# Cross attention of a decoder kernel: one table of slots over all sequences, and a 16-bit cast moved from GpSimd to ScalarE

## The chip, the cores and the metric

The kernel runs on one core of one Trainium2 chip. The metric is device time in microseconds from start to end of the program on that core. Engines by the names of the profile: PE is TensorE (PEld its weight loads), DVE VectorE, ACT ScalarE, POOL GpSimd, SP SyncE, which here issues DMAs.

## The reference

Six stages work on x of shape (8, 256, 256): gated linear attention, cross attention, experts, rotary attention, memory readout, routed feed-forward, each followed by adding the input and a layer norm. The change is in the second:

```python
q = (x @ Wq + bq).reshape(b, s, 16, 128).transpose(0, 2, 1, 3)
k = (ctx @ Wk + bk).reshape(b, 1601, 4, 128).transpose(0, 2, 1, 3)
v = (ctx @ Wv + bv).reshape(b, 1601, 4, 128).transpose(0, 2, 1, 3)
k, v = repeat(k, 4), repeat(v, 4)
q, k = rmsnorm(q, qn_w), rmsnorm(k, kn_w)
scores = einsum('bhsd,bhed->bhse', q, k) / sqrt(128) + mask
out = einsum('bhse,bhed->bhsd', softmax(scores), v)
x = layernorm(x + out.transpose(0, 2, 1, 3).reshape(b, s, 2048) @ Wo)
```

## The kernel before

Everything that TensorE multiplies in cross_stage is split into two 16-bit parts (hi, lo); a product is three matmuls: hi x hi, hi x lo, lo x hi. A sequence has 256 rows in 2 tiles of 128; with 16 heads that makes 32 "heads" n of 128 rows each, and 8 units (4 heads with one K group). The context has 1601 rows in 13 tiles of 128, the last of 65, and in 4 chunks c of up to 512.

One sequence is one pass of a hardware loop (Fori) on each engine. Its first part walks through 21 units, 13 of K and 8 of Q: PE projects (L776), DVE adds the bias (L1065), ACT squares (L946), DVE sums (L1092), POOL takes the power -1/2 (L724) and scales (L729), PE turns the result (L798), ACT and DVE take its hi and lo parts (L957/L960, L1083/L1086). K units also bring a V tile (L949, L1099). ACT and DVE split the context first (L929, L1029), into buffers that overlie those of the probabilities, so only when the sequence before has been mixed.

The second part runs over the heads, each in 4 slots j. Scores of head n + 2 go to PSUM chunk by chunk (L810); DVE adds the mask, writes them to SBUF and takes the maximum (L1042), then one reduction and one shift (L1047, L1049). ACT takes the exponential of head n + 1 in two pieces, of 1024 and 577 columns (L966). The probabilities are turned in two ways. For the first 8 tiles POOL casts them to 16 bits (L746) and takes the rest (L748), and SP issues two transposing DMAs (L687, L691). The other 5 tiles PE turns in slots 2 and 3 (L829); ACT copies the hi part (L992), DVE takes the lo part (L1110), and two PSUM banks serve in turn. PE mixes pairs of heads with V (L856); the sums' reciprocals are spread (L1118, L1119, L839, L974), DVE divides (L1126), ACT and POOL split (L980, L736), PE multiplies with Wo (L868). After the last pair DVE adds the residual (L1146), and the layer norm is done early in the next pass.

The order on each engine is the order of the code; engines are tied by semaphores, in the loop against values of a register. All six stages follow each other with barriers between them.

## Time and profile before

| | us |
|---|---|
| median of 3 runs | 3312.99 (3308.9 to 3315.35) |
| the profiled execution | 3306.42 |
| its span | 3304.7 |
| granted TensorE clock, mean | 0.954 |
| PE busy | 2913.0 (88%) |
| DVE busy | 2385.2 (72%) |
| ACT busy | 1801.4 (55%) |
| POOL busy | 1770.9 (54%) |
| cross attention, first load issued to last store issued | 152.9 to 2177.1 |

A busy share is an average over stages with different limits. Start lengths of neighbouring operations overlap in the records by about 0.1 us (a 512-column matmul is shown with 0.38 us and the next starts 0.215 us after it), so the pace is read from starts, not from lengths. "Idle before, <-X" names what the engine waited for last.

### The profile page before, as it was taken

The numbers are of one execution on the slowest core, as the hardware profiler recorded it, in microseconds if no ns is written. First come the engines' busy times: TensorE is split into PE (matmuls) and PEld (weight loads), VectorE is DVE, ScalarE is ACT, GpSimd is POOL, SyncE is SP. The second block draws the span as 40 slices with busy tenths as digits, with TensorE's granted clock in tenths as the row PEclk, the third lists the DMA queues.
The fourth block names the chain that finished last, engine by engine and source line by source line (L and its number), as shares of the span: only waits on it lengthen the run. The fifth ranks groups of instructions, "written<-read, shape, count | busy, mean of one in ns | idle before, by whom it ended". The sixth has DMA issues, their size and how long they took to land. (4 is left out here: it accounts for less than half of the span.)

```text
span 3304.7 us, 70666 instructions
## 1 busy us (share of the span) xinstructions
PE 2913.0 (88%) x21844; PEld 2006.7 (61%) x21844; DVE 2385.2 (72%) x7068; ACT 1801.4 (55%) x4141; POOL 1770.9 (54%) x1531
## 2 busy tenths in 40 slices
PE   7679989989989989989989989959589989977989
PEld 6546746746756756756756756746356666665666
DVE  4487777777777777777777777746688888875646
ACT  5455545545545545545545545534276767765544
POOL 0056666666656656656656656610255555547720
PEclk9889999999999999999999999979799999998979
DMA  1225615615615625625625615620334444436510
GB/s 42 74 95 94 100 54 91 102 54 90 101 55 90 100 57 89 98 60 88 98 62 86 97 41 84 97 68 30 101 76 78 79 81 87 84 71 203 172 63 26
DMA packets 770206, 274.16 MB, mean 83 GB/s; under 512 B 714608, under 2 KB 762232, under 8 KB 768252
## 3 DMA queue, kind: packets, MB, share of 16 engines
q1 hardware_dynamic: 769790, 269.11, 41.2%
...
## 5 line engine op out<-in xcount | busy, mean ns | idle before, releaser
L1042 DVE CUSTOM_DVE_ANT_0 cross_sc_sb<-ps,cross_mask_sb 128x512 f32<-128x512 f32 (+1 forms) x1024 | 575.9, 572 | 156.2 <-PE ps L810 134.8
L966 ACT ACTIVATE cross_sc_sb<-cross_sc_sb,cross_nmx_sb 128x1024 f32<-128x1024 f32 (+1 forms) x512 | 493.9, 965 | 319.0 <-DVE cross_nmx_sb L1049 319.0
L856 PE MATMUL ps<-cross_pT_sb,cross_v_hi_sb 128*128 128x256 f16 (+1 forms) x3328 | 598.2, 273 | 20.7 <-DVE cross_pT_sb L1110 16.7
L856 PE MATMUL ps<-cross_pT_sb,cross_v_lo_sb 128*128 128x256 f16 (+1 forms) x1664 | 453.2, 272 | 0.0
L856 PEld LDWEIGHTS ps<-cross_pT_sb,cross_v_hi_sb 128*128 128x128 f16 (+1 forms) x3328 | 313.1, 100 | 122.6 <-DVE cross_pT_sb L1110 24.4
L1110 DVE TENSOR_TENSOR cross_pT_sb<-ps,cross_pT_sb 128x512 f16<-128x512 f32 (+1 forms) x512 | 249.4, 487 | 149.1 <-ACT cross_pT_sb L992 149.0
L810 PE MATMUL ps<-cross_kT_hi_sb,cross_qT_hi_sb 128*128 128x512 f16 (+1 forms) x1024 | 345.0, 338 | 9.9 <-DVE cross_mx_sb L1042 9.4
L746 POOL CAST cross_bq_sb<-cross_sc_sb 128x1024 f16<-128x1024 f32 x256 | 265.6, 1037 | 149.4 <-ACT cross_sc_sb L966 149.4
L810 PE MATMUL ps<-cross_kT_lo_sb,cross_qT_hi_sb 128*128 128x512 f16 (+1 forms) x1024 | 345.5, 337 | 0.0
L810 PE MATMUL ps<-cross_kT_hi_sb,cross_qT_lo_sb 128*128 128x512 f16 (+1 forms) x1024 | 343.3, 337 | 0.0
L992 ACT CAST cross_pT_sb<-ps 128x512 f16<-128x512 f32 (+1 forms) x512 | 212.7, 415 | 174.9 <-PE ps L829 174.7
L736 POOL TENSOR_TENSOR cross_raw_sb<-cross_oT_sb,cross_raw_sb 128x256 f16<-128x256 f32 x128 | 85.9, 671 | 367.3 <-ACT cross_raw_sb L980 367.3
L2262 ACT ACTIVATE rotary_sc_sb<-rotary_sc_sb,rotary_nm_sb 128x128 f32<-128x128 f32 (+1 forms) x512 | 228.1, 447 | 99.7 <-DVE rotary_nm_sb L2341 99.5
L946 ACT ACTIVATE cross_sc_sb<-cross_raw_sb 128x512 f32<-128x512 f32 (+1 forms) x168 | 105.9, 630 | 265.1 <-DVE cross_raw_sb L1065 265.1
L829 PE MATMUL ps<-ident,cross_sc_sb 128*128 128x128 f32 (+1 forms) x1280 | 229.6, 277 | 11.0 <-DVE cross_pT_sb L1110 6.3
L829 PEld LDWEIGHTS ps<-ident,cross_sc_sb 128*128 128x128 f32 (+1 forms) x1280 | 159.1, 140 | 111.9 <-DVE cross_pT_sb L1110 67.3
L2067 POOL TENSOR_TENSOR rotary_rot_sb<-rotary_byc_sb,rotary_bys_sb 128x512 f32<-128x512 f32 x80 | 102.8, 1285 | 208.6 <-DVE rotary_bys_sb L2331 208.6
L724 POOL TENSOR_TENSOR cross_rr_sb<-cross_msq_sb,neg_half 128x4 f32<-128x4 f32 x168 | 169.4, 1008 | 74.7 <-DVE cross_msq_sb L1095 52.3
L748 POOL TENSOR_TENSOR cross_xT_sb<-cross_sc_sb,cross_bq_sb 128x1024 f16<-128x1024 f32 x88 | 187.6, 2132 | 7.1
L748 POOL TENSOR_TENSOR cross_bq_sb<-cross_sc_sb,cross_bq_sb 128x1024 f16<-128x1024 f32 x88 | 187.6, 2131 | 7.1
L729 POOL TENSOR_TENSOR cross_sc_sb<-cross_raw_sb,cross_rr_sb 128x512 f32<-128x512 f32 (+1 forms) x168 | 179.2, 1066 | 15.6 <-PE ps L798 3.2
L776 PE MATMUL ps<-cross_wk_hi_sb,cross_pT_sb 128*128 128x512 f16 (+1 forms) x416 | 148.3, 398 | 37.8 <-DVE cross_pT_sb L1029 37.8
...
## 6 DMA issues: line engine op xcount, KB each, us to landing
...
```

What stands on the lines that cost most here:

```text
L724: pool.tensor_tensor(rr[:, j % 3, :], msq[:, j % 2, :], k.neg_half[:, 0:NKV], ALU.pow)\
L729: pool.tensor_tensor(nrm[j % 2][0:m, :].rearrange("p (g d) -> p g d", g=NKV), raw[j % 3][0:m, :].rearrange("p (g d) -> p g d", g=NKV), rr[ ...
L746: pool.tensor_copy(hi, p).then_inc(split_hi, 1)
L748: pool.tensor_tensor(lo, p, hi, ALU.subtract).then_inc(split_lo, 1)
L810: last = pe.matmul(bank(SB[x % 3])[:, 0:w], qT[q][:, u, (n % G) * P:(n % G + 1) * P], kT[kk][:, g, e0:e0 + w], start=q + kk == 0, stop=q == 1)
L829: last = pe.transpose(t_bank(x)[0:rows[e], (e % G) * P:(e % G + 1) * P], sc[n % 3][:, e * P:e * P + rows[e]], ident[:])
L856: last = pe.matmul(bank(OB[m % 2])[:, 0:2 * P], v[vv][0:rows[e], e, g * HD:(g + 1) * HD], pT(m % 2, pp, e)[0:rows[e]].rearrange("p g s -> ...
L966: ins = act.activation(piece, piece, ACT.Exp, bias=nmx[:, n % 3:n % 3 + 1], accum_out=sums[:, n, part:part + 1])
L992: act.copy(pT_p[m % 2][0][0:r, G * j - DT:G * j - DT + ne, n % 2, :], t_bank(t_index[n, j])[0:r, 0:ne * P].rearrange("p (e s) -> p e s", e ...
L1042: dve.tensor_tensor_reduce(sc[n % 3][:, e0:e0 + w], bank(SB[x % 3])[:, 0:w], mask[:, st, e0:e0 + w], 1.0, -3.0e38, ALU.add, ALU.max, mx[:, ...
L1110: dve.tensor_tensor(lo, t_bank(t_index[n, j])[0:r, 0:ne * P].rearrange("p (e s) -> p e s", e=ne), hi, ALU.subtract).then_inc(t_dve, 1)
L2262: last = act.activation(part, part, ACT.Exp, bias=nm[:, m % 4, st:st + 1], scale=-1.0, accum_out=sums[:, n, st:st + 1])
```

## The change

cross_stage is written out over all eight sequences without a loop. A table of slots replaces it: BND = 24 slots precede the first head, and a sequence takes PERIOD = 144 slots, in which the next one's first 24 are contained. Each engine walks through the same slots, and in each does what stands in the tables for it:

```diff
+    BND = 24
+    PERIOD = HEADS * SLOTS - 2 * SLOTS + BND
+    base = lambda i: BND + PERIOD * i
+    FIRST, LAST = -3, base(B - 1) + HEADS * SLOTS + 20
+    mix_tiles = list(range(DT, ET)) + list(range(DT))
...
+    V_SLOTS = (-11, -10, -9, -8, -7, -6, -5, -4, -2, 0, 2, 4, 6)
...
+        h = base(i)
+        for n in range(HEADS):
+            for j in range(SLOTS):
+                scores_at[h + SLOTS * (n - 2) + j] = (i, n, j)
+                if j >= DJ:
+                    probs_at[h + SLOTS * n + j] = (i, n, j)
+            for part in range(2):
+                exp_at[h + SLOTS * (n - 1) + 2 * part] = (i, n, part)
+            split_at[h + SLOTS * n - 3] = (i, n)
+        for m in range(PAIRS):
+            last = m - PAIRS + 2
+            for x in range(PARTS):
+                mix_at[h + PARTS * (m + 1) + x] = (i, m, x)
...
+        for e in range(ET):
+            t = h - BND + e
+            key_at[t], raw_at[t + 1], sum_at[t + 2], scaled_at[t + 2], kturn_at[t + 4] = ((i, "k", e),) * 5
+        for u in range(UNITS):
+            t = h + 16 * u - 24 if u else h - 40 if i else h - 25
+            lags = (1, 3, 7, 11) if u or i else (1, 2, 2, 4)
+            query_at[t] = raw_at[t + lags[0]] = sum_at[t + lags[1]] = scaled_at[t + lags[2]] = \
+                qturn_at[t + lags[3]] = (i, "q", u)
+        for w, t in enumerate(V_SLOTS):
+            v_at[h + t] = (i, mix_tiles[w])
...
```

V's projections lie from 11 slots before a sequence's first head to 6 after it. V, the turns of K, Q and x, the probabilities and the spread sums now share the two banks TB, and K and Q projections share the three banks of the scores; every wait is against a constant:

```diff
-                def bank_read(x):
-
-                    if x >= 2:
-                        n, j = order[x - 2]
-                        if n == "r":
-                            pe.wait_ge(t_act, at(i, T_PS, r_count(j)))
-                        else:
-                            pe.wait_ge(t_dve, at(i, PE_SLOTS * HEADS, d_count(n, j)))
...
+            def bank_read(x):
+                if x >= 2:
+                    if t_order[x - 2][0] == "r":
+                        pe.wait_ge(t_act, x - 1)
+                    else:
+                        pe.wait_ge(t_dve, d_count[x - 2])
...
```

The cast of the probabilities for the DMA turns is ACT's, straight behind the first piece of the exponential; POOL keeps the subtraction:

```diff
-                    pool.tensor_copy(hi, p).then_inc(split_hi, 1)
-                    pool.wait_ge(split_hi, at(i, HEADS, n + 1))
-                    pool.tensor_tensor(lo, p, hi, ALU.subtract).then_inc(split_lo, 1)
...
+            def split(i, n):
+                p, hi, lo = sc[n % 3][:, 0:CUT], stage_hi[n % 3], stage_lo[n % 3]
+                if d_before(i, n):
+                    pool.wait_ge(turned_lo_d[n % 3], d_before(i, n))
+                if i >= 1 and n == 2:
+                    pool.wait_ge(s.xo_stored, 16 * i)
+                pool.wait_ge(split_hi, head(i, n) + 1)
+                pool.tensor_tensor(lo, p, hi, ALU.subtract).then_inc(split_lo, 1)
...
+                    if d_before(i, n):
+                        act.wait_ge(turned_hi_d[n % 3], d_before(i, n))
+                    if i == 0 and n == 0:
+                        act.wait_ge(w_ready, w_index["o", 1] + 1)
+                        act.wait_ge(bias_ps, 1)
+                    act.wait_ge(exp_head, head(i, n) + 1)
+                    act.copy(stage_hi[n % 3], piece).then_inc(split_hi, 1)
```

The maximum is carried from chunk to chunk in its accumulator (L1241 on of the new kernel), so the separate reduction is gone; the context's low part is POOL's, in 8 pieces, and its buffers are its own; context, mask and query bias are loaded in pieces; the layer norm follows its own sequence. K's weights, the first quarter of Q's and the first context chunk are loaded and split ahead of the other weights, each with its own semaphore:

```diff
+            load_x(0)
+            load_w(("q", 0), wq_rows[:, :, group[0]])
+            sp.dma_start(bk_s[:], bk.partition_broadcast(P)).then_inc(small_loaded, 16)
+            sp.dma_start(bv_c[:], bv).then_inc(small_loaded, 16)
+            sp.dma_start(nw[:, 0:1], qn).then_inc(small_loaded, 16)
+            sp.dma_start(nw[:, 1:2], kn).then_inc(small_loaded, 16)
+            load_bq(0)
+            load_w("k", wk.rearrange("(c p) n -> p c n", p=P))
+            for c in range(NC):
+                first_context(c)
+            load_w("v", wv.rearrange("(c p) n -> p c n", p=P))
+            for c in range(NC):
+                load_mask(0, 0, c)
+            load_w(("q", 1), wq_rows[:, :, group[1]])
+            for x in range(2):
+                load_w(("o", x), wo_rows[:, half[x], :])
+            for g in range(2, NKV):
+                load_w(("q", g), wq_rows[:, :, group[g]])
+            load_x(1)
+            load_bq(1)
...
```

ACT's list in the middle of a sequence, before. L966 is the exponential, L980 and L974 output and spread, L992 the copy of turned probabilities:

```order
L966 ACTIVATE cross_sc_sb,cross_sums_sb<-cross_sc_sb,cross_nmx_sb 128x1024
L980 CAST cross_raw_sb<-cross_oT_sb 128x256
L991 REGISTER_ALU
L992 CAST cross_pT_sb<-ps 128x4x128
L973 REGISTER_ALU
L974 COPY cross_raw_sb<-ps 128x256
L966 ACTIVATE cross_sc_sb,cross_sums_sb<-cross_sc_sb,cross_nmx_sb 128x577
L991 REGISTER_ALU
L992 CAST cross_pT_sb<-ps 65x128
```

The same place now (L1090, L1112, L1106, L1073 in that order, and L1099 the cast):

```order
L1090 ACTIVATE cross_sc_sb,cross_sums_sb<-cross_sc_sb,cross_nmx_sb 128x1024
L1099 CAST cross_stage_sb<-cross_sc_sb 128x1024
L1112 CAST cross_oT_hi_sb<-cross_oT_sb 128x256
L1073 CAST cross_pT_sb<-ps 128x4x128
L1106 COPY cross_spread_sb<-ps 128x256
L1090 ACTIVATE cross_sc_sb,cross_sums_sb<-cross_sc_sb,cross_nmx_sb 128x577
L1073 CAST cross_pT_sb<-ps 65x128
```

One instruction came in between the exponential's first piece and the output's hi part, ahead of the copies; the register operations are gone.

PE's list at the end of a sequence before: the last outputs (L868), then the loop's branch, and behind it the first K projection (L776):

```order
L868 MATMUL ps<-cross_wo_lo_sb,cross_raw_sb 128x256
L868 MATMUL ps<-cross_wo_hi_sb,cross_raw_sb 128x256
L764 REGISTER_ALU
L764 COMPARE_AND_BRANCH
L661 UNCONDITIONAL_BRANCH
```

```order
L764 ISA
L776 MATMUL ps<-cross_wk_hi_sb,cross_pT_sb 128x512
L776 MATMUL ps<-cross_wk_lo_sb,cross_pT_sb 128x512
L776 MATMUL ps<-cross_wk_hi_sb,cross_pT_sb 128x512 x2
```

PE's list at such a handover now: K projection (L873), turn of an earlier K tile (L906), mixing of the last pair of the sequence before (L966):

```order
L873 MATMUL ps<-cross_wk_hi_sb,cross_ctx_hi_sb 128x512
L873 MATMUL ps<-cross_wk_lo_sb,cross_ctx_hi_sb 128x512
L873 MATMUL ps<-cross_wk_hi_sb,cross_ctx_lo_sb 128x512
L906 MATMUL ps<-ident,cross_nrm_sb 128x128 x4
L966 MATMUL ps<-cross_pT_sb,cross_v_sb 128x256 x6
L873 MATMUL ps<-cross_wk_hi_sb,cross_ctx_hi_sb 128x512
L873 MATMUL ps<-cross_wk_lo_sb,cross_ctx_hi_sb 128x512
```

Work of two sequences now alternates: six matmuls of a K tile, a turn, one or two tiles of mixing. 13 K projections stand so, one a slot.

POOL's list before, in the second part of a sequence (L746 cast, L748 subtraction, L736 output):

```order
L746 CAST cross_bq_sb<-cross_sc_sb 128x1024
L748 TENSOR_TENSOR cross_xT_sb<-cross_sc_sb,cross_bq_sb 128x1024
L741 REGISTER_ALU
L743 REGISTER_ALU
L746 CAST cross_bq_sb<-cross_sc_sb 128x1024
L748 TENSOR_TENSOR cross_z_sb<-cross_sc_sb,cross_bq_sb 128x1024
L734 REGISTER_ALU
```

POOL's list now at a handover (L822 subtraction, L826 output, L803, L805 and L810 the normalisation of a K tile of the next sequence):

```order
L826 TENSOR_TENSOR cross_oT_lo_sb<-cross_oT_sb,cross_oT_hi_sb 128x256
L822 TENSOR_TENSOR cross_stage_sb<-cross_sc_sb,cross_stage_sb 128x1024
L803 TENSOR_SCALAR cross_rr_sb<-cross_msq_sb 128x4
L805 TENSOR_TENSOR cross_rr_sb<-cross_rr_sb,neg_half 128x4
L810 TENSOR_TENSOR cross_nrm_sb<-cross_sc_sb,cross_rr_sb 128x512
L803 TENSOR_SCALAR cross_rr_sb<-cross_msq_sb 128x4
```

The cast is gone, and the normalisation of K, which had a part of the loop to itself, stands among the subtractions.

## Rows read from the trace of the kernel before

**Rows 1.** The page's block 1: busy us (share of the span) xinstructions.
```profile
PE 2913.0 (88%) x21844; PEld 2006.7 (61%) x21844; DVE 2385.2 (72%) x7068; ACT 1801.4 (55%) x4141; POOL 1770.9 (54%) x1531
```

**Rows 2.** Source line 121, stores: engine, operation, count, ns, first and last start.
```profile
L121 SPq DMA_DIRECT2D rows<-cross_xo_sb x8: 380/396/413, 442.4 to 2177.1; - x8
L121 SPq MOVE rows<-cross_xo_sb x7: 38/38/38, 442.3 to 1938.2; - x7
```

**Rows 3.** Table by stretches: length, busy us by engine, granted clock, DMA share, GB/s.
```profile
740.00:750.00 10.00, 6.58 (x34) 3.66 (x33) 8.01 (x16) 4.90 (x9) 6.58 (x7) 0.88 0.00 1
770.00:910.00 140.00, 138.84 (x1055) 100.16 (x1053) 105.92 (x353) 80.51 (x183) 89.52 (x65) 1.00 0.64 100
920.00:930.00 10.00, 6.26 (x55) 4.93 (x52) 1.12 (x2) 2.23 (x4) 1.34 (x2) 0.92 0.30 114
```

**Rows 4.** Timeline at a handover: start, us, engine, operation [idle before <-releaser].
```profile
930.55 1.23 DVE L1029 TENSOR_TENSOR cross_pT_sb<-cross_ctxT_sb,cross_pT_sb 128x1024 f16<-128x1024 f32 x1 [2.44 <-issue]
931.84 0.61 PE L776 MATMUL ps<-cross_wk_hi_sb,cross_pT_sb 128*128 128x512 f16 x1 [4.53 <-DVE cross_pT_sb L1029]
```

**Rows 5.** Timeline, PE: K projection, transposes of probabilities, mixing.
```profile
210.96 0.38 PE L776 MATMUL ps<-cross_wk_hi_sb,cross_pT_sb 128*128 128x512 f16 x1
211.17 0.38 PE L776 MATMUL ps<-cross_wk_lo_sb,cross_pT_sb 128*128 128x512 f16 x1
...
822.66 0.60 PE L829 MATMUL ps<-ident,cross_sc_sb 128*128 128x128 f32 x4
823.10 0.38 PE L856 MATMUL ps<-cross_pT_sb,cross_v_hi_sb 128*128 128x256 f16 x2
823.32 0.27 PE L856 MATMUL ps<-cross_pT_sb,cross_v_lo_sb 128*128 128x256 f16 x1
```

**Rows 6.** Timeline, DVE: the shifted maximum of two heads, 24 heads apart.
```profile
783.42 0.15 DVE L1049 TENSOR_SCALAR cross_nmx_sb<-cross_mxn_sb 128x1 f32<-128x1 f32 x1
...
912.74 0.15 DVE L1049 TENSOR_SCALAR cross_nmx_sb<-cross_mxn_sb 128x1 f32<-128x1 f32 x1
```

**Rows 7.** Groups by shape, 690 to 939.3 us: count, busy us, mean ns, idle.
```profile
L966 ACT ACTIVATE cross_sc_sb<-cross_sc_sb,cross_nmx_sb 128x1024 f32<-128x1024 f32 x32 | 36.8, 1150 | 39.9 <-DVE cross_nmx_sb L1049 39.9
L992 ACT CAST cross_pT_sb<-ps 128x512 f16<-128x512 f32 x32 | 18.6, 581 | 21.5 <-PE ps L829 21.5
L929 ACT CAST cross_pT_sb<-cross_ctxT_sb 128x1024 f16<-128x1024 f32 x3 | 3.1, 1048 | 2.3 <-issue 2.3
L746 POOL CAST cross_bq_sb<-cross_sc_sb 128x1024 f16<-128x1024 f32 x32 | 33.2, 1038 | 18.5 <-ACT cross_sc_sb L966 18.5
L729 POOL TENSOR_TENSOR cross_sc_sb<-cross_raw_sb,cross_rr_sb 128x512 f32<-128x512 f32 x20 | 21.4, 1069 | 1.7 <-PE ps L798 0.2
L724 POOL TENSOR_TENSOR cross_rr_sb<-cross_msq_sb,neg_half 128x4 f32<-128x4 f32 x21 | 21.2, 1008 | 8.4 <-DVE cross_msq_sb L1095 5.6 <-PE ps L798 2.7
L1065 DVE SCALAR_TENSOR_TENSOR cross_raw_sb<-ps,cross_bk_sb 128x512 f32<-128x512 f32 x12 | 8.2, 687 | 3.0 <-PE ps L776 2.8
L1092 DVE TENSOR_REDUCE cross_msq_sb<-cross_sc_sb 128x4 f32<-128x512 f32 x20 | 13.7, 685 | 2.5 <-ACT cross_sc_sb L946 1.4
```

**Rows 8.** Timeline, ACT and PE: copies and transposes of the probabilities of two heads.
```profile
823.48 0.58 ACT L992 CAST cross_pT_sb<-ps 128x512 f16<-128x512 f32 x1
824.84 0.32 PE L829 MATMUL ps<-ident,cross_sc_sb 128*65 128x128 f32 x1
...
829.52 0.59 ACT L992 CAST cross_pT_sb<-ps 128x512 f16<-128x512 f32 x1 [1.52 <-PE ps L829]
```

**Rows 9.** Source line 1118, the addition of the sums: count, ns least/median/most.
```profile
L1118 DVE TENSOR_TENSOR cross_rsum_sb<-cross_sums_sb x128: 146/983/1151, 264.4 to 2165.2; 128x2 f32<-128x2 f32 x128
```

**Rows 10.** Timeline and source line 829, start of the stage.
```profile
170.66 0.43 DVE L1010 COPY cross_raw_sb<-cross_bv_sb 128x512 f32<-128x512 f32 x1 [21.11 <-DMA cross_nw_sb<-x_kn]
187.33 0.61 PE L776 MATMUL ps<-cross_wk_hi_sb,cross_pT_sb 128*128 128x512 f16 x1 [7.51 <-DVE cross_pT_sb L1029]
L829 PE MATMUL ps<-ident,cross_sc_sb x1280: 272/273/327, 257.1 to 2164.3; 128*128 128x128 f32 x146, 128*65 128x128 f32 x37
```

1166 lines of the change are left out of this document (651 added, 515 removed).

## The prediction

> **What bounds the kernel now.** I read the page's block of busy times first [rows 1]: PE is busy 88% of the span, far ahead of DVE (72%), ACT (55%) and POOL (54%). The change touches only the cross attention, so the next thing is how long that stage is and how it repeats. The stores of its results [rows 2] give both: eight stores, the first at 442.4 us, the seventh at 1938.2, the last at 2177.1. Six gaps in 1495.8 us make a period of 249.3 us for one sequence.
>
> Then the table by stretches of one such period [rows 3]. In the middle (770 to 910 us) PE is busy 138.8 of 140 us at full clock. Where one sequence hands over to the next (920 to 930) it is busy 6.26, with a granted clock of 0.92 and DVE at 1.12; and where the keys are done and the first heads begin (740 to 750) it is 6.58 at 0.88. So inside a period there is one long stretch in which PE is the bound, and two holes where nothing is.
>
> The timeline shows the first hole [rows 4]: PE's first projection of the new sequence starts at 931.84 after 4.53 us of idleness, released by DVE's low part of the context, which itself started only at 930.55 after 2.44 us put down to "issue". The output of one sequence, the loop's end and the splitting of the next context stand in a row.
>
> How much is to be won is worked out from PE's own pitch. Starts of neighbouring matmuls [rows 5] are 0.215 us apart for 512 columns (210.96 to 211.17) and 0.109 for 256 (823.10 to 823.32, two of them); four transposes take 0.44 (822.66 to 823.10), 0.109 each. A head costs more than its columns, since it has three matmuls of 65 columns that are too short to cover the next load of weights, and waits for banks. Its pace is therefore taken whole: DVE's negated maximum is written at 783.42 and, 24 heads on, at 912.74 [rows 6], 5.388 us a head, with all its scores, transposes, mixing and output in it.
>
> One sequence then needs on PE: 32 heads x 5.388 = 172.4 us; K and V of 13 tiles, 12 matmuls each, and Q of 8 units, 6 each, 204 matmuls x 0.2155 = 44.0; 84 + 4 transposes x 0.109 = 9.6. Together 226.0 us. The period is 249.3. The 23.3 us between them are the holes, the low clock in them, and small waits in the projections.
>
> **The change part by part.**
>
> *Overlap over all sequences.* The table of slots puts the K projections of sequence i+1 (24 slots, of 144 in a period) beside the last two heads' transposes and mixing of sequence i, the V projections beside those and the first scores, and a Q unit into every 16th slot. Output, residual and normalisation of i lie behind running matmuls. PE's list is never empty at a handover, so of the 23.3 us all can go that the other engines don't need. What they need, for the 24 slots of the handover:
>
> - PE: 13 K and 9 V projections and one Q (138 x 0.2155 = 29.7), 13 turns and 4 slots of probabilities and 2 spreads (66 x 0.109 = 7.2), 26 tiles of mixing (78 x 0.109 = 8.5), 8 slots of scores (4.1), 4 outputs (2.6): 52 us.
> - DVE: for each K tile a bias add, a sum of squares and a low part at 0.687, 0.685 and about 0.69 [rows 7], 26.8; 9 low parts of V 6.2; the first heads' maxima 5; the rest about 6: 44 us. But in the 8 slots where only K tiles run it is 18.6 against PE's 19.7.
> - POOL: for each K tile 1.008 (power) + 1.069 (scaling) [rows 7] + a small add, which I estimate at 0.15 to 0.25 from DVE's 0.15 for a small operand [rows 6]: 2.3 us; in those same 8 slots 19.2 us against PE's 19.7.
>
> Three engines within 5% of each other in order and with waits do not all reach 100%. I charge 2 us a handover for this. V, K turns and probabilities now share two PSUM banks (before, V had two of its own): a V bank comes back only after ACT's 0.58 and DVE's 0.69 and the hops, about 1.5 us, while PE has only about 1.0 to 1.3 of other work in the three slots with both: 2 us. Sum 4 us.
>
> *The cast on ACT.* POOL loses 32 casts a sequence of 1.038 us, 33.2 us in all [rows 7]; ACT gains 32. Its price on ACT is read from ACT's cast of the same shape out of SBUF, 1.048 us [rows 7], 33.5 us a sequence. Over 16 slots in the middle PE needs 4 x 5.388 + 1.29 + 0.44 = 23.3 us; ACT is busy 80.5 of 140 us there today [rows 3], 58% or 12.4 us of the four heads' 21.6; with 4 x 1.048 for casts and 2 x 0.6 for a Q unit (its squares and its turn, by the copy of 0.581 us [rows 7]) that is 17.8, with a piece of context 18.9. There is room. What can hurt is the place: the cast stands between the first exponential and the copy of transposed probabilities, on which DVE's low part and PE's next transposes hang. In even heads that copy today waits 1.52 us for PE [rows 8], so the cast hides there. In odd heads it starts at 823.48 directly behind the output's cast, and PE's next transpose at 824.84 follows DVE's low part [rows 8]. With the cast, that copy comes about 0.3 us later, less 0.16 to 0.19 for the maximum that no longer needs a reduction of its own: 0.1 to 0.15 us x 16 odd heads, 2 us a sequence. Bounds: 0, and the whole 1.05 in each odd head, 17 us. I take 2, since the row of today shows ACT waiting 39.9 us of a sequence for the negated maximum [rows 7], which is more than the 33.5 added.
>
> *Work moved.* The context's low part goes from DVE to POOL: 8 pieces, 6 of about 1.07 by the scaling row, into slots where POOL is half idle: nothing. The context, mask and bias loads are cut up and threaded between the transposing DMAs on SP; their waits are on work one or two slots back, and the transposes have about 4 us in hand before mixing wants them: nothing. If that cover goes, a late transpose stops PE outright.
>
> DVE's 128x2 addition for the sums shows 983 ns as its median and 146 at the least [rows 9]; it is the one frequent DVE operation here with two operands in SBUF. "SBUF — State Buffer" of the Trainium skill (Who interferes with whom) says that such an instruction shuts out, or is shut out by, a GpSimd instruction that reads SBUF, for that whole instruction. By that rule the addition waits for a POOL subtraction today, and would wait in the handover, where POOL is nearly always busy; two additions there at +0.8 us would make the sum 1.7 us a period worse at most, 12 us in all. Without the rule it is nothing. The range covers it.
>
> So the period is 226.0 + 4 + 2 = 232 us, bounds 226 and 243 (the upper one with 6 for a late cast, and 11 for the handover). Seven periods: 7 x (249.3 - 232) = 121 us less.
>
> *Start.* Today DVE's first operation waits 21.11 us for the last small load behind all weights, and PE's first projection starts at 187.33 [rows 10]. Now K's weights and a quarter of Q's stand in front, and each part has its own wait: about 1.75 MB before the first context piece instead of 5 MB and more; I put the first projection at 166. From there 24 slots: DVE has 44 us plus 12 for the weights' low parts plus 4 for the context, 60; PE 42 plus 7 for the bias product. So the first transposes of probabilities come near 228 instead of 257.1 [rows 10]: 29 us less (bounds 15 and 35).
>
> *End.* Today from that transpose of the last sequence to its store: 2177.1 - 257.1 - 7 x 249.3 = 175 us. Now the heads carry the seven remaining Q units: 32 x 5.388 + 7 x 1.73 + 2 for casts + 4 for the last chain = 190: 15 us more.
>
> Sum: 121 + 29 - 15 = 135 us less. The profiled execution took 3306.4 us (its span 3304.7), so 3171 by it; the median of the runs is 3313, 7 us higher, so 3178. I say 3175.
>
> **The rivals.**
>
> *The pace of a head goes to ACT.* ACT, DVE's maximum and ACT again form a ring: exponential, cast, copies, second exponential, last copy, then low part, maximum, shift. That is ACT's 3.1 us a head of today (12.4 by 4), the cast's 1.05, and about 0.8 for three small DVE operations like the one of 0.15 us in [rows 6] and the hops, an estimate: 4.95 us, below 5.388. If hops and Q units bring it to 5.75, 30 heads x 8 x 0.36 = 86 us come back: 3261. For it: ACT's 18.9 of 23.3 in the busiest slots, and a ring with 0.4 us of slack. Against: 39.9 us of waiting [rows 7].
>
> *The handover is paced by POOL and DVE.* If K slots take 3.1 us instead of 2.5 and the V slots 3.3, a handover costs 10 to 12 more, 7 of them and the first 80: 3255.
>
> *The holes go and no new waits come.* Period 226: 42 us less, 3133.
>
> *Slower.* The cast stands in the open in every head: ACT's copy of the probabilities comes a whole 1.05 us later, the two banks shared by all turns come back that much later, and PE, which has no other list to go to, waits each time: 32 x 8 x 1.05 = 269 us instead of the 16 (8 x 2) charged above: 3175 - 16 + 269 = 3428. It turns the change into a loss from 0.6 us a head on: (135 + 16) / 256. Against it: in even heads the copy waits for PE, not PE for it.
>
> **How the numbers follow.** The forecast (period 229 to 238) 0.68; no new waits 0.06; ACT's pace 0.10; handover 0.08; slower 0.05; no difference or less, for reasons I don't see, 0.03. The range reaches from 3128, the floor, to 3255, where the two middle rivals sit. Two runs of this kernel can be told apart from about 0.2%, some 7 us. Faster 0.92 (the first four), same 0.02, slower 0.06.
>
> **What would show it.** In the profile after: stores of the stage 232 us apart; PE's first K projection near 166; no granted clock below 0.95 between 260 and 2020; nmx to nmx 5.4 to 5.5 us in slots without a Q unit; PE idle before the transposes of odd heads grown by 0.1 to 0.2 us; in the handover POOL above 90% and PE above 93%. Wrong if POOL or ACT shows no idle time over whole heads, if PE waits for a DMA at the mixing of the first eight tiles, or if the handover takes over 65 us.

## The result, and the profile after

The changed kernel took **3367.2 us** (median of 4 runs, 3360.8 to 3372.2) against 3312.6 for the kernel before on the same chip: 54.6 us more, a ratio of 1.0164 with a 95% interval of 1.0143 to 1.0186. The forecast was 3175, with a chance of 0.92 for faster. It was wrong in sign.

Against [rows 1], block 1 of the page of the changed kernel:

```profile
PE 2873.3 (85%) x21844; PEld 1999.4 (59%) x21844; DVE 2263.1 (67%) x6618; ACT 2065.6 (61%) x4399; POOL 1601.5 (48%) x1499
```

POOL has lost 169 us of work and ACT has gained 264, as meant. DVE has lost 122. No engine is fuller than before but ACT, and ACT stands at 61%.

The stage's eight stores, against [rows 2]:

```profile
L751 SPq DMA_DIRECT2D rows<-cross_z_sb x8: 377/377/386, 503.6 to 2238.2; - x8
```

The last one comes 61.1 us later than before (2238.2 against 2177.1), so the whole loss lies in this stage. The first transposes of probabilities of each sequence cut it into three. Those of the first sequence stand at 246.42 (before: 257.1 [rows 10]), those of the eighth at 2030.55:

```profile
246.42 0.60 PE L939 MATMUL ps<-ident,cross_sc_sb 128*128 128x128 f32 x4
...
2030.55 0.60 PE L939 MATMUL ps<-ident,cross_sc_sb 128*128 128x128 f32 x4
```

The start is 10.7 us shorter, seven periods are (2030.55 - 246.42) / 7 = 254.9 us each instead of 249.3, 39.0 us more in all, and from there to the store it is 207.7 instead of 175, 32.7 more. The sum is 61.0, the 61.1 of the stores within rounding.

The table by stretches, against [rows 3] (length, busy us of PE, PEld, DVE, ACT and POOL, granted clock, DMA share, GB/s):

```profile
700.00:710.00 10.00, 7.83 (x50) 4.86 (x49) 6.66 (x12) 4.19 (x8) 8.68 (x11) 1.00 0.06 11
740.00:750.00 10.00, 10.00 (x53) 4.97 (x52) 7.36 (x18) 4.34 (x8) 0.67 (x1) 1.00 0.10 28
770.00:910.00 140.00, 124.66 (x936) 89.28 (x935) 94.53 (x290) 98.63 (x189) 73.38 (x58) 1.00 0.59 111
```

The two holes with their low clock are gone: the granted clock is 1.00 in every one of these stretches, and PE is busy 7.83 of 10 us early in the handover. But the long middle, in which PE was busy 138.84 of 140 us, now has it at 124.66. The change closed the holes between sequences and opened many small ones inside them. What PE waits for over one period (engine, line, who it waits for: us in all, times, longest):

```profile
PE ps L939 <- DVE cross_pT_sb L1221: 21.3, 16, 1.8
PE ps L906 <- POOL cross_nrm_sb L810: 2.3, 4, 0.9
```

That makes sixteen waits of 1.33 us, one in each odd head, ahead of the transposes of probabilities. The timeline shows two places: the start of the stage (170 to 198 us, taken up further down), and one such wait (from 839.29 on). The columns are (start us, us, engine, line, operation, [idle before <-releaser]):

```profile
170.44 0.59 PE L873 MATMUL ps<-cross_wq_hi_sb,cross_xT_sb 128*128 128x512 f16 x1 [11.46 <-DVE cross_xT_sb L1207]
...
172.96 0.63 PE L873 MATMUL ps<-cross_wk_hi_sb,cross_ctx_hi_sb 128*128 128x512 f16 x1
...
183.15 1.23 DVE L1303 SCALAR_TENSOR_TENSOR cross_wv_lo_sb<-cross_sc_sb,cross_wv_hi_sb 128x1024 f16<-128x1024 f32 x1
183.15 1.32 POOL L803 TENSOR_SCALAR cross_rr_sb<-cross_msq_sb 128x4 f32<-128x4 f32 x1
...
194.40 2.29 DVE L1303 SCALAR_TENSOR_TENSOR cross_wo_lo_sb<-cross_pT_sb,cross_wo_hi_sb 128x2048 f16<-128x2048 f32 x1 [1.31 <-ACT cross_wo_hi_sb L1129]
195.14 2.46 POOL L810 TENSOR_TENSOR cross_nrm_sb<-cross_sc_sb,cross_rr_sb 128x512 f32<-128x512 f32 x1
...
839.29 0.15 DVE L1246 TENSOR_SCALAR cross_nmx_sb<-cross_nm_sb 128x1 f32<-128x1 f32 x1
839.48 1.15 ACT L1090 ACTIVATE cross_sc_sb<-cross_sc_sb,cross_nmx_sb 128x1024 f32<-128x1024 f32 x1 [1.21 <-DVE cross_nmx_sb L1246]
839.59 0.60 PE L939 MATMUL ps<-ident,cross_sc_sb 128*128 128x128 f32 x4
840.80 1.04 ACT L1099 CAST cross_stage_sb<-cross_sc_sb 128x1024 f16<-128x1024 f32 x1
841.75 0.40 ACT L1112 CAST cross_oT_hi_sb<-cross_oT_sb 128x256 f16<-128x256 f32 x1
842.06 0.58 ACT L1073 CAST cross_pT_sb<-ps 128x512 f16<-128x512 f32 x1
842.67 0.69 DVE L1221 TENSOR_TENSOR cross_pT_sb<-ps,cross_pT_sb 128x512 f16<-128x512 f32 x1 [1.54 <-ACT cross_pT_sb L1073]
843.51 0.30 PE L939 MATMUL ps<-ident,cross_sc_sb 128*65 128x128 f32 x1 [1.79 <-DVE cross_pT_sb L1221]
...
845.03 0.15 DVE L1246 TENSOR_SCALAR cross_nmx_sb<-cross_nm_sb 128x1 f32<-128x1 f32 x1
```

Read the part from 839.29 on as a ring, a chain of waits that comes back to its own start one head later. The new maximum of a head (L1246) starts the first exponential. Behind it in ACT's list stand the cast (L1099), the output's cast (L1112), and only then the copy of the transposed chunk that PE had finished at about 840.2. DVE's low part follows the copy and gives the PSUM bank back. PE's next transposes need that bank, because the spread transpose (L948) took the other one in between. Behind those transposes stand the last scores, and these give the next maximum. From maximum to maximum it is 5.74 us, and every step of it waits for the one before. In even heads, whose intervals are the longer ones (6.9 to 7.3 us), nothing stands between the transposes but PE's own work, and no wait of PE shows there.

### The profile page after: what moved, and what is told of

Same layout as the page of the kernel before. It is cut to its first block and busy times, and to the rows that moved or that the text cites. A ratio compares the mean times of both kernels' runs of the same rounds, so it can differ in the third digit from the quotient of the medians.

```text
span 3362.6 us, 65322 instructions
## 1 busy us (share of the span) xinstructions
PE 2873.3 (85%) x21844; PEld 1999.4 (59%) x21844; DVE 2263.1 (67%) x6618; ACT 2065.6 (61%) x4399; POOL 1601.5 (48%) x1499
## 5 line engine op out<-in xcount | busy, mean ns | idle before, releaser
L966 PE MATMUL ps<-cross_pT_sb,cross_v_sb 128*128 128x256 f16 (+1 forms) x4992 | 708.7, 273 | 7.9 <-DVE cross_pT_sb L1221 7.9
L1090 ACT ACTIVATE cross_sc_sb<-cross_sc_sb,cross_nmx_sb 128x1024 f32<-128x1024 f32 (+1 forms) x512 | 494.5, 966 | 298.8 <-DVE cross_nmx_sb L1246 298.8
L822 POOL TENSOR_TENSOR cross_stage_sb<-cross_sc_sb,cross_stage_sb 128x1024 f16<-128x1024 f32 x176 | 375.2, 2132 | 581.8 <-ACT cross_stage_sb L1099 581.8
L966 PEld LDWEIGHTS ps<-cross_pT_sb,cross_v_sb 128*128 128x128 f16 (+1 forms) x4992 | 472.8, 98 | 119.8 <-DVE cross_pT_sb L1221 9.2
L1241 DVE CUSTOM_DVE_ANT_0 cross_sc_sb<-ps,cross_mask_sb,cross_nm_sb 128x512 f32<-128x512 f32 (+1 forms) x768 | 453.0, 590 | 101.0 <-PE ps L930 99.7
L822 POOL TENSOR_TENSOR cross_z_sb<-cross_sc_sb,cross_stage_sb 128x1024 f16<-128x1024 f32 x80 | 170.6, 2133 | 245.3 <-ACT cross_stage_sb L1099 245.3
L1099 ACT CAST cross_stage_sb<-cross_sc_sb 128x1024 f16<-128x1024 f32 x256 | 267.6, 1045 | 22.0
L1073 ACT CAST cross_pT_sb<-ps 128x512 f16<-128x512 f32 (+1 forms) x512 | 214.3, 419 | 99.9 <-PE ps L939 99.9
L1241 DVE CUSTOM_DVE_ANT_0 cross_sc_sb<-ps,cross_mask_sb 128x512 f32<-128x512 f32 x256 | 176.6, 690 | 41.3 <-PE ps L930 34.9
L805 POOL TENSOR_TENSOR cross_rr_sb<-cross_rr_sb,neg_half 128x4 f32<-128x4 f32 x168 | 173.2, 1031 | 14.0
L2383 PE MATMUL ps<-ident,rotary_sc_sb 128*128 128x128 f32 x768 | 136.9, 287 | 37.9 <-ACT rotary_sc_sb L2462 19.5
L2541 DVE CUSTOM_DVE_ANT_0 rotary_sc_sb<-ps,rotary_cm_sb 128x128 f32<-128x128 f32 (+1 forms) x512 | 161.1, 352 | 6.8 <-PE ps L2374 5.9
```

The costliest lines, as they stand in the source:

```text
L805: pool.tensor_tensor(rr[0:m, x % 4, :], rr[0:m, x % 4, :], k.neg_half[0:m, 0:NKV], ALU.pow)\
L822: pool.tensor_tensor(lo, p, hi, ALU.subtract).then_inc(split_lo, 1)
L966: last = pe.matmul(ps[:, OB[m % 2], 0:2 * P], v[vv][0:rows[e], e, g * HD:(g + 1) * HD], pT(m % 2, pp, e)[0:rows[e]].rearrange("p g s -> p ...
L1073: act.copy(pT_p[m % 2][0][0:r, G * j - DT:G * j - DT + ne, n % 2, :], t_bank(x)[0:r, 0:ne * P].rearrange("p (e s) -> p e s", e=ne)).then_i ...
L1090: act.activation(piece, piece, ACT.Exp, bias=nmx[:, n % 3:n % 3 + 1], scale=-1.0, accum_out=sums[:, n, part:part + 1]).then_inc(exp_done i ...
L1099: act.copy(stage_hi[n % 3], piece).then_inc(split_hi, 1)
```

## The experiments

All times are medians; the kernel before took 3306.8 to 3310.8 us beside them, against 3312.6 beside the change, so differences from the change itself are good to some 5 us. "Odd interval" and "even interval" are the times from maximum to maximum in the middle of a sequence that end in an odd and in an even head of the order above: 5.74 and 6.9 to 7.3 us in the changed kernel (with the Q unit or its turn in the even one).

### The two halves of the change apart

**Run 1: the new order, with the cast left on POOL** (and with it the waits that stood ahead of it on ACT).

```diff
-                    act.copy(stage_hi[n % 3], piece).then_inc(split_hi, 1)
+                pool.tensor_copy(hi, p).then_inc(split_hi, 1)
```

> The changed kernel with the cast of the probabilities back on POOL, in front of its subtraction; all else as changed. Theory A (the cast lengthens a ring: first exponential, cast, output's cast, copy of the turned probabilities, DVE's low part, the PSUM bank comes back, PE turns the next four slots' last tile, scores of the last chunk, maximum, exponential): pairs of heads go from 12.8 us to about 11.7, 8 x 16 x 1.1 = 140 us less than the changed kernel, so about 3225, and PE's wait for the bank (169 us in 129 odd heads) falls below 30. Theory B (the slot table itself, with V, K and Q turns in the two banks, costs it): 3340 or more, and the wait stays.

Measured 3276.8 us, ratio 0.9905 (0.9888 to 0.9921). **Run 2: the kernel before, with the cast alone moved to ACT**, behind the first exponential.

> The kernel before with the cast alone moved to ACT, in the same place behind the first exponential. Theory A: the ring is the same there, so odd heads slow down by about 1.1 us: 8 x 16 x 1.1 = 140 us more than before, about 3450, with PE waiting some 1.3 us before the last tile's transpose of each odd head. Theory B, and the prediction's own charge of 2 us a sequence: 3313 to 3335.

Measured 3393.7, ratio 1.0265 (1.0239 to 1.0291). So the cast on ACT costs 90 us in the new order (86 by the ratios) and 87 in the old one. The new order alone gains 30, not some 150. The two halves add, and each missed its forecast. That the two costs are alike is in part chance, for they lie in different places: in the old order the odd intervals grow by 0.51 us only (5.34 to 5.85), the even ones shrink by 0.10, and the first three intervals of a sequence grow by 2.6 us together; in the new one the odd intervals grow by 1.15, and the first ones are 1.5 to 4 us shorter with the cast on ACT (below, run 17). What carries the cast's time in the old order was not followed further. Run 1's timeline:

```profile
785.67 0.15 DVE L1245 TENSOR_SCALAR cross_nmx_sb<-cross_nm_sb 128x1 f32<-128x1 f32 x1
...
788.75 0.30 PE L946 MATMUL ps<-ident,cross_sc_sb 128*65 128x128 f32 x1 [0.65 <-DVE cross_pT_sb L1220]
...
790.26 0.15 DVE L1245 TENSOR_SCALAR cross_nmx_sb<-cross_nm_sb 128x1 f32<-128x1 f32 x1
```

The odd interval is 4.59 us, 1.15 less than with the cast, whose length is 1.04. A wait of 0.65 us is left at the same place even without it.

### Is it ACT's load or the cast's place and length?

**Run 3: the cast behind the second exponential** instead of the first (`if part == 1:`).

> The changed kernel with ACT's cast moved behind the second exponential, two slots later; the same work on ACT. Theory A: the ring is 1.05 us shorter, as in the run with POOL's cast: about 3225. A rival, that ACT's load as such paces the heads (it is busy 70 to 75% there): no change from 3367, since the load is the same.

Measured 3476.5, ratio 1.0505 (1.0487 to 1.0523): 109 us worse than the change. The odd intervals did shrink, from 5.74 to 4.90 us, as the theory has it, but the even ones, 6.9 to 7.3 in the change, grew to between 7.6 and 8.5. There the cast now delays ACT's copy of the last chunk, and DVE's last maximum stands behind that chunk's low part:

```profile
842.52 1.03 ACT L1099 CAST cross_stage_sb<-cross_sc_sb 128x1024 f16<-128x1024 f32 x1
...
844.69 0.29 DVE L1221 TENSOR_TENSOR cross_pT_sb<-ps,cross_pT_sb 65x128 f16<-65x128 f32 x1 [1.45 <-ACT cross_pT_sb L1073]
...
846.26 0.15 DVE L1246 TENSOR_SCALAR cross_nmx_sb<-cross_nm_sb 128x1 f32<-128x1 f32 x1
```

ACT's work is the same as in the change, and the time is 109 us apart, so the amount of work on ACT alone does not set the time; its place does.

**Run 4: the dose.** ACT casts columns 0 to 511, POOL the rest.

> The changed kernel with half of the cast's columns (0 to 511) on ACT behind the first exponential and the other half on POOL. If each 0.1 us that stands on ACT behind the first exponential costs 0.1 us of an odd head (theory R, a ring with no slack), the half gives back half of the cast's 87 to 90 us: 3320 to 3330, a pair 12.3 to 12.4. If the cast costs by ACT's load above a threshold (theory L), the half gives nearly all of it back: 3275 to 3290. If what costs is an instruction more on ACT and its wait, not its length, hardly any comes back: 3350 to 3370.

Measured 3319.4, ratio 1.0031 (1.0017 to 1.0044): half of the cast gives back 48 of the 90 us. ACT's half takes 0.62 us instead of 1.04, which is 0.42 less, and the odd interval fell by the same 0.42, to 5.32:

```profile
838.19 0.62 ACT L1104 CAST cross_stage_sb<-cross_sc_sb 128x512 f16<-128x512 f32 x1
```

In odd heads the cast costs microsecond for microsecond. The whole of it gives back less than this ratio promises (90 us for 1.04), since with all of it on POOL the first intervals of a sequence get longer (run 17).

**Run 5: another member of the ring taken out.** The output's cast, 0.40 us, goes from ACT to POOL.

```diff
-                act.copy(oT_p[m % 2][0], oT[:]).then_inc(oT_hi, 1)
+                pool.tensor_copy(oT_p[m % 2][0], oT[:]).then_inc(oT_hi, 1)
```

> The changed kernel, the probabilities' cast on ACT, with one other operation moved: the 0.40 us output cast of a pair (128x256) is done by POOL, just ahead of its low part, instead of by ACT between the exponential's cast and the copy of the second chunk. Theory R: the ring of the odd heads is 0.40 to 0.50 us shorter, so each of the odd intervals falls from 5.74 to 5.25 to 5.35 us: 15 to 16 times 0.45 a sequence, 8 sequences, 50 to 58 us less, 3305 to 3320. Theory L (ACT's load in proportion: 16 x 0.4 = 6.4 us a sequence of the cast's 33.4, whose cost was 87 to 90 us): 17 us less, 3348. If ACT is not in the ring at all: 3360 to 3370.

Measured 3335.3, ratio 1.0065 (1.0046 to 1.0085): 32 us less, between the two theories. The odd interval fell from 5.74 to 5.44 us, 0.30 for 0.40 taken out. The operation is not the cast of the probabilities and is done once a pair, and it gives back a third of what the cast costs. So what counts is time in the ring, and not the cast as such. **Run 6: the same on top of run 1.**

> Both casts on POOL, the overlapped order; with the output cast on ACT this took 3277 us, its odd intervals 4.6 us. Theory R: PE still waited 0.65 us in each odd head for the low part behind ACT's copy, so the 0.4 to 0.5 us come off there too: 45 to 60 us less, 3215 to 3235. If the odd heads are bound by DVE or by PE itself there: 3265 to 3280.

Measured 3256.0, ratio 0.9821 (0.9796 to 0.9847): 21 us less than run 1 (28 by the ratios). The odd interval went from 4.6 to 4.29 where it alternates with 4.53, so the ring bounded the new order only in part.

### Where PE meets the low parts

**Run 7: the spread transpose one slot later, run 8: one slot earlier**, both with the cast on ACT.

```diff
-            spread_at[h + 8 * m + (14 if last <= 0 else 10)] = (i, m)
+            spread_at[h + 8 * m + (15 if last < 0 else 14 if last == 0 else 10)] = (i, m)
```

> The changed kernel with the spread of the reciprocals one slot later, so that in odd heads too the last tile's transposes take the bank that is free instead of the one that waits for the low part just behind the cast; the cast stays where it is. Theory A: PE's wait before those transposes goes, and the pace falls towards 5.8 us a head with projections: 3230 to 3270. Rival (ACT's load, or the cast's latency by another way): 3350 or more.

> The changed kernel with one number altered: the spread transpose of a pair stands one slot earlier in the first 15 pairs of a sequence (8m+13, in the slot after the odd head's slot 0), the cast stays on ACT. Theory R (the ring: the new maximum, first exponential, cast, output cast, copy of the second probability chunk, its low part on DVE, bank free, third transpose, mixing, last scores, maximum): with the spread ahead of both probability transposes of the odd head the third one no longer needs the bank that is released last, so PE's 1.33 us wait in each odd head goes and moves at most in part to the transpose before it. A pair of heads takes 11.9 to 12.2 us instead of 12.8, a sequence 242 to 247 instead of 254.9, the kernel 3275 to 3310. Theory L (ACT's load alone, wherever things stand): 3350 to 3375, as the change itself. Theory M (the wait only moves, as it did when the spread went one slot later: 3348): PE now waits about 1.3 us at the odd head's transpose or spread in its slot 1 or 2, time 3340 to 3370.

Measured 3348.4 for the later one, ratio 1.0127 (1.0107 to 1.0146), and 3380.7 for the earlier one, 1.0223 (1.0205 to 1.0242). In both the wait moved, to the spread transpose and to the mixing matmuls (what PE waits for in run 7, 700 to 950 us):

```profile
PE ps L948 <- DVE cross_pT_sb L1221: 13.4, 15, 1.3
PE ps L966 <- DVE cross_pT_sb L1221: 4.9, 15, 1.0
```

Run 8's timeline tells more than its time, for in its odd interval of 5.46 us no step waits for PE:

```profile
790.19 0.15 DVE L1246 TENSOR_SCALAR cross_nmx_sb<-cross_nm_sb 128x1 f32<-128x1 f32 x1
...
790.38 1.15 ACT L1090 ACTIVATE cross_sc_sb<-cross_sc_sb,cross_nmx_sb 128x1024 f32<-128x1024 f32 x1 [1.21 <-DVE cross_nmx_sb L1246]
...
791.71 1.04 ACT L1099 CAST cross_stage_sb<-cross_sc_sb 128x1024 f16<-128x1024 f32 x1
...
792.66 0.37 ACT L1106 COPY cross_spread_sb<-ps 128x256 f32<-128x256 f32 x1
792.93 0.41 ACT L1112 CAST cross_oT_hi_sb<-cross_oT_sb 128x256 f16<-128x256 f32 x1
793.23 0.59 ACT L1073 CAST cross_pT_sb<-ps 128x512 f16<-128x512 f32 x1
...
793.86 0.69 DVE L1221 TENSOR_TENSOR cross_pT_sb<-ps,cross_pT_sb 128x512 f16<-128x512 f32 x1 [1.81 <-ACT cross_pT_sb L1073]
794.46 0.74 DVE L1241 CUSTOM_DVE_ANT_0 cross_sc_sb<-ps,cross_mask_sb,cross_nm_sb 128x512 f32<-128x512 f32 x1
...
795.33 0.27 DVE L1241 CUSTOM_DVE_ANT_0 cross_sc_sb<-ps,cross_mask_sb,cross_nm_sb 128x65 f32<-128x65 f32 x1
...
795.65 0.15 DVE L1246 TENSOR_SCALAR cross_nmx_sb<-cross_nm_sb 128x1 f32<-128x1 f32 x1
```

Maximum, exponential, cast, spread copy, output cast, copy, low part, maximum of the third chunk, low part and maximum of the last: ACT and DVE hand over to each other without a gap. They do so only because their lists are worked off in order. The copy needs no data of the new maximum, and the maximum none of the low part.

**Run 9: the cast on POOL and the spread one slot earlier; run 10: that, and DVE instead of POOL adding epsilon to the mean squares.**

> The cast on POOL as in the kernel before, the overlapped order, and the spread one slot earlier. With the cast on POOL alone the kernel took 3277 us, with pairs of 11.9 us of which PE still waited 0.65 us for the low part of the second chunk. Theory R: that wait goes, the pair comes to 11.3 us or a little less, a sequence to 233 to 238, the kernel to 3190 to 3240, which is faster than the kernel before by 2 to 4%. Theory M (the wait moves): 3265 to 3285.

> As the kernel with the cast on POOL and the spread one slot earlier, but the small addition of epsilon to the mean squares is done by DVE right behind its reduction instead of by POOL. For the first K projections and the handover. Theory P (POOL paces them: its addition of 0.23 us alone takes 1.13 us beside DVE's two-input operations): a K unit takes POOL 0.3 to 1.1 us less, the start is 3 to 8 us shorter and each handover 2 to 6 us, together 20 to 50 us less than without the edit. Theory D (DVE and the chain through it pace them): DVE has about 0.1 to 0.2 us more for each of the 13 units, so the same time or up to 15 us more.

Measured 3270.4, ratio 0.9883 (0.9862 to 0.9903), and 3275.8, ratio 0.9916 (0.9890 to 0.9942). The handovers stayed within 0.4 us and the heads of a sequence got 1 us slower, so POOL's small addition does not pace the handover. The maximum of the first head came 4 us earlier in run 10 (237.9 against 242.0), but it stands between 237 and 245 us in all runs with the new order, whatever their edit, so a gain at the start is not shown. Within the heads, run 9's wait stood in one place, ahead of the first mixing matmuls of a pair:

```profile
792.25 0.39 PE L973 MATMUL ps<-cross_pT_sb,cross_v_sb 128*128 128x256 f16 x2 [0.85 <-DVE cross_pT_sb L1220]
```

**Run 11: run 9 with the mixing of each pair one slot later** (and the division and output of the last two pairs of a sequence with it).

```diff
-                mix_at[h + PARTS * (m + 1) + x] = (i, m, x)
+                mix_at[h + PARTS * (m + 1) + x + 1] = (i, m, x)
```

> The cast on POOL, the spread one slot earlier (3270 us without more) and all mixing matmuls of a pair one slot later. In the former kernel PE waited 0.85 us ahead of the first mixing matmuls of each odd head for DVE's low part, 62.5 us in all. Theory R (ring closed through the mixing): with a slot of slack most of that wait goes, 3205 to 3245. Theory M (PE only waits elsewhere, at a transpose or for a maximum): 3260 to 3290.

Measured **3186.4**, ratio 0.9620 (0.9596 to 0.9644): 84 us less than run 9. The table of 770 to 880 us, run 9 above and run 11 below, and run 11's stores:

```profile
770.00:880.00 110.00, 105.24 (x801) 77.16 (x799) 79.82 (x244) 62.40 (x141) 79.91 (x68) 1.00 0.64 118
770.00:880.00 110.00, 110.00 (x846) 81.02 (x844) 85.28 (x255) 67.67 (x152) 84.14 (x71) 1.00 0.67 122
```

```profile
L751 SPq DMA_DIRECT2D rows<-cross_z_sb x8: 377/378/387, 475.3 to 2052.1; - x8
```

The first transposes of probabilities stand at 242.1 and the eighth ones at 1864.9: a period of 231.8 us. The wait was a matter of one slot in the table of the mixing.

**Run 12: run 11 with the cast on ACT in every head**, that is, the change with the spread and the mixing moved.

> As the fastest kernel so far, but with the cast on ACT in every head as in the change. Theory R2 (two rings: one through PE, which the later mixing opens; one in ACT and DVE alone, new maximum, first exponential, cast, spread copy, output cast, copy, low part, third maximum, low part, last maximum, 5.45 us without a gap, which no list of PE opens): the odd interval stays at 5.4 to 5.5 us. PE's work of a pair is 11.1 to 11.3 us, so the even interval could shrink to 5.8 if PE has enough ahead of it: then 3180 to 3230; if it can't, since the even interval stays at 6.9, the pair is 12.3 us and the time 3290 to 3310. I take the second for likelier: 3295. Theory L (ACT's load): 87 us above 3186, 3273.

Measured 3250.3, ratio 0.9819 (0.9794 to 0.9844). The same stretch:

```profile
770.00:880.00 110.00, 106.85 (x806) 75.50 (x805) 79.98 (x250) 81.83 (x161) 61.10 (x49) 1.00 0.66 120
```

The odd interval stayed at the 5.45 us of run 8. The even ones, 7.3 to 7.7 there, shrank to between 6.3 and 6.5, which is neither 5.8 nor 6.9. Of the cast's 90 us 64 are left. So the chain of ACT and DVE is real, and this slot of slack in PE's list does not open it, but PE takes part of it back in the even heads. The 3250 also lies 23 us below what the expectation gives for ACT's load.

### The exponentials half a head later

If copies must not stand behind the next exponential, the exponentials could stand behind the copies: **runs 13 and 14, both exponentials two slots later**, with the cast on ACT and on POOL, and **runs 15 and 16, the mixing one slot later as well**, on POOL and on ACT.

```diff
-                exp_at[h + SLOTS * (n - 1) + 2 * part] = (i, n, part)
+                exp_at[h + SLOTS * (n - 1) + 2 * part + 2] = (i, n, part)
```

> The changed kernel, cast on ACT, with both exponentials of a head written two slots later (half a head), so that in ACT's list the copy of the second probability chunk of head n stands ahead of the first exponential of head n+1 and its cast. Theory R (what costs is the ring: maximum, first exponential, cast, copy, low part, PE's next transposes or mixing, scores, maximum): the copy no longer waits for the new maximum, the ring has half a head more of slack, PE's 1.33 us wait in odd heads falls below 0.5 us. A pair of heads 11.4 to 12.2 instead of 12.8, the kernel 3225 to 3310. Theory L (ACT's load, wherever it stands): no change, 3350 to 3375. Theory M (only the place of the wait moves, now to the third copy, ahead of the first mixing matmuls, as in the run with the spread one slot earlier): 3340 to 3390.

> The same two slots for the exponentials, with the cast on POOL as in the kernel before; without the shift this kernel took 3277 us. Theory R: the 0.65 us wait of odd heads goes, a pair comes from 11.9 to 11.2 to 11.6 us, 3200 to 3250. Theory M: 3265 to 3290.

> As the kernel with the cast on POOL and the exponentials two slots later, and all mixing matmuls of a pair one slot later, so that the first of them has a slot of slack behind DVE's low part of the last probability chunk. Theory R: the second way in which the ring closes on PE (through the first mixing matmuls) is open too, no wait over 0.3 us is left in the heads, 3180 to 3235, and at least 15 us below the kernel without the later mixing. If the first mixing matmuls were not waiting: the same time as that kernel within 8 us.

> Cast on ACT, exponentials two slots later and mixing one slot later. Theory R: with both closings of the ring open ACT's 33 us more per sequence stand in time that ACT has (it is busy 61 to 75% of a middle stretch): 3190 to 3260, within 30 us of the same kernel with the cast on POOL. Theory L: still 60 us or more above that kernel.

Measured 3638.2, 3442.1, 3431.1 and 3509.4 (ratios 1.098, 1.039, 1.036 and 1.060): four forecasts missed, and all four slower than the change. The slots of ACT's other work had been chosen with the exponentials where they were. In run 14:

```profile
856.81 0.28 PE L992 MATMUL ps<-cross_wo_hi_sb,cross_oT_hi_sb 128*128 128x256 f16 x1 [1.11 <-POOL cross_oT_lo_sb L833]
...
863.81 0.41 ACT L1111 CAST cross_oT_hi_sb<-cross_oT_sb 128x256 f16<-128x256 f32 x1 [1.53 <-DVE cross_oT_sb L1264]
...
869.94 0.63 ACT L1089 ACTIVATE cross_sq_sb<-cross_raw_sb 128x512 f32<-128x512 f32 x1 [2.91 <-DVE cross_raw_sb L1179]
```

ACT now stands idle in front of the output's cast and of the squares, whose inputs aren't there yet, with an exponential ready behind them. Odd intervals were 4.6 as wished, even ones 7.4 to 9.1. The two runs with the cast on ACT add something: their odd interval is 5.42 us, against 4.55 in the two with it on POOL, and they are 196 and 78 us slower than these. So the shift did not take the cast out of the way. In run 16 it stands, at 858.94, straight behind the exponential that starts at 857.60, ACT's copy of the last chunk follows it at 859.89, and the low part and the maximum (860.70) stand behind that copy, as in run 3. The runs show that one operation moved alone in such a list only changes which wait counts. A shift of the exponentials together with the output's cast and the squares was not tried.

### The first heads

**Run 17: the change with the cast on ACT in heads 0 and 1 of each sequence alone**, on POOL in the other 30.

> The changed kernel with the 16-bit cast on ACT for heads 0 and 1 of each sequence and on POOL for the other 30. Theory P (the first heads are long with the cast on POOL because the DMA turns of head 0 and 1 start behind POOL's cast; on ACT they take 6.9 and 5.75 us against 8.7 to 9.2 and 5.4 to 7.4): the middle as with the cast on POOL, the first heads as with the change, 7 sequences x 2.5 to 3.5 us less than 3277: 3250 to 3262. If the first heads are long for another reason: 3270 to 3285.

Measured 3248.4, ratio 0.9812 (0.9794 to 0.9830), 28 us below run 1. In run 1 the second and third intervals of a sequence (from the second sequence on) take 8.7 to 9.2 and 5.4 to 7.4 us, here 6.9 and 5.4. The time came just below the expected range, but not for the reason given, that the DMA turns start late behind POOL's cast. The timeline of run 1 at that place, and under it that of run 17:

```profile
730.21 1.04 POOL L827 CAST cross_stage_sb<-cross_sc_sb 128x1024 f16<-128x1024 f32 x1
...
730.69 2.91 DVE L1289 TENSOR_SCALAR cross_z_sb<-cross_z_sb,cross_mv_sb,cross_rstd_sb 128x256 f32<-128x256 f32 x2
...
731.33 2.12 POOL L829 TENSOR_TENSOR cross_stage_sb<-cross_sc_sb,cross_stage_sb 128x1024 f16<-128x1024 f32 x1
...
733.52 0.68 DVE L1220 TENSOR_TENSOR cross_pT_sb<-ps,cross_pT_sb 128x512 f16<-128x512 f32 x1
```

```profile
725.60 0.73 DVE L1303 TENSOR_SCALAR cross_z_sb<-cross_z_sb,cross_mv_sb,cross_rstd_sb 128x256 f32<-128x256 f32 x2
```

DVE's normalisation of the sequence before takes 2.91 us for its two instructions while POOL casts and subtracts, and 0.73 where POOL is still waiting for ACT's cast. Behind it stands the low part for which PE waits, 2.72 us in run 1 at 734.34 and 0.92 in run 17. It is so in all seven sequences in which a normalisation falls beside heads: 7 x (2.91 - 0.73) = 15 us of the 19 that lie between the two profiled executions. In run 1 TensorE's granted clock also fell to 0.50 (the 1.2 GHz level) from 736.00 to 737.50, after that idle stretch; in run 17 it is 1.00 throughout this place.

**Run 18: this together with run 11.**

> The fastest kernel so far (3186 us: cast on POOL, spread one slot earlier, mixing one slot later) with the cast on ACT for heads 0 and 1 of each sequence, as in the run that took 3248 us. If both gains stand apart, the second and third intervals fall from 15.2 to 12.3 us in each of 7 sequences, 20 us less: 3162 to 3172. If POOL's late start is hidden by PE's new slack anyway: 3180 to 3190.

Measured **3168.8**, ratio 0.9583 (0.9557 to 0.9609). That is 18 us below run 11, where 20 were expected, so the two gains stand side by side. The first intervals confirm it: they are 6.9 and 5.4 us again.

## Why the prediction was wrong

**The cast on ACT: this step failed.** It was charged at 2 us a sequence, 16 in all, as a delay of 0.1 to 0.15 us in odd heads, on the ground that ACT shows 39.9 us of waiting for the maximum [rows 7]. Run 1 against the change measures 90 us, and 1.15 us in an odd head. By itself this would have left the forecast at 3178 + 74 = 3252, still faster; the sign needed the term under the third heading too. But taking the cast back is enough to make the change faster than the kernel before, by 30 us. Its own upper bound, 17 us a sequence, held the truth of about 12; the value taken did not. The reason given was the fault. Time that ACT waits for the maximum is not spare time when the maximum itself waits for ACT: in run 12 ACT is busy 81.83 of 110 us, and the cast still costs 64 us. "Perfetto Trace Analysis" of the Trainium skill (Identifying the Most-Contended Engine) goes by occupancy: the engine with the highest is the one to optimise first. Here that is PE, at 88% before and 85% after, and the trace agrees in so far as the loss is time in which PE waits. Reading ACT's 55% as room for more work was the prediction's own step, and 90 us stand against it.

**The rival of ACT's pace** had a ring, but not this one. It ran through the second exponential and the last copy, 4.95 us by estimate, and "if hops and Q units bring it to 5.75", 86 us come back. The odd interval is 5.74, and that match is luck. The ring of the change leaves ACT after the copy at 842.06 and goes by DVE, the bank and PE, while the second exponential runs beside it. The estimate also spread ACT's work evenly (3.1 us a head), though the output's cast (0.40) falls in odd heads alone. A pair is not two equal heads: a chain that is slower than PE in the odd head costs even if the pair's mean is faster. It was given a chance of 0.10, where [rows 8] already showed the copy in the odd head starting without a wait for PE. Its own sum, 3261, lies outside the range, which ends at 3255.

**The overlap's own waits: a term that wasn't in the sum, and the second step that failed.** The heads were taken over whole from the old order, as if a new table kept all distances between producer and consumer. Run 1 showed 243 us a period where 226 + 4 = 230 had been charged without the cast. Run 11 shows the missing piece: 90 us between run 1 and run 11 for two distances of one slot, 6 for the spread alone (run 9) and 84 for the mixing on top of it.

**The period of 232** is what run 11 measures (231.8), but that is luck: two errors cancel, and the kernel is one with the cast on POOL. Its heads 3 to 31 take 154.9 us; less 7 Q units of 1.73 that makes 5.10 us a head, not 5.388. Counting says the same: a head's 9 matmuls of 512 columns, 22.5 of 256, 6 transposes and 3 short ones, at the pitches of [rows 5] and 0.03 us for a short one, make 5.1 us. (The three matmuls of 65 columns start 0.03 to 0.04 us apart in the kernel before, at 787.97, 788.00 and 788.04, and the next matmul at 788.07; they did not wait for their weights there.) So the old 5.388 held about 0.3 us in which PE did not start work at its pitch, although it showed busy 138.84 of 140 us [rows 3]; what filled them is not shown. The same skill section says that the busy share of matmuls is no good measure of how near TensorE is to its limit, and here the trace agrees: 5.388 and 5.10 both show as nearly full. On the other side 231.8 - 32 x 5.10 - 44.0 - 9.6 = 15 us of a period are neither heads' nor projections' work, where 4 were charged. The floor of 226 was none, since the same sum with 5.10 a head gives 216.8; the shortest period of any run is 229.5 (run 18, from first maximum to first maximum), so no run went below 226 either.

**Start.** K's projection was forecast at 166 and came at 172.96; the first transposes at 228 and came at 246.42: 10.7 us less instead of 29, below the bound of 15. Q's first projection, at 170.44, was already 4 us late. Behind it PE waits 18 us in all for POOL's scaling ahead of the turns, and from 180 to 200 us POOL is busy 17.3 of 20 us; part of that is the coupling of POOL to DVE (below), which was missing. How much it cost is not shown. The first ten microseconds of matmuls also ran at a granted clock of 0.71, where the sum took full speed. Between runs the start moves by up to 8 us (see run 10).

**End.** Forecast 190, measured 207.7 in the change and 187.2 in run 11. The length was right for a kernel without the cast's and the mixing's waits.

**The slower rival** named the right operation and the right bank, and put it in every head at 1.05 us. By its own sum it makes the change a loss from 0.6 us a head on. Measured: heads 3 to 31 take 179.7 us against 165.5 in run 1, 0.5 us a head, all of it in the odd ones. That alone would not have made a loss; the rest is what the overlap itself didn't bring.

**Right:** in the change the holes and the low clock are gone (granted clock 1.00 from 260 to 2020 us), and the cut up loads and the context's low part on POOL show in no wait of PE. The handover itself came out dearer than its 4 us: from 700 to 740 us PE is busy 7.7 to 9.7 of 10 us, not over 93%, and waits 27.5 us in all for POOL's scaling, about 4 a sequence. From the 3178 of the sum to 3367 it is 189 us: 74 for the cast above its charge (run 1), 90 for the two distances (runs 1 and 11), and 24 that run 11 still lacks, 14 of them at the start. Taken in the other order the same two terms are 64 for the cast (run 12 against run 11) and 117 for the distances (the change against run 12): they overlap in the even heads.
